# Attention in units of two token tiles, with scores made twice and values in column tiles

### What does this kernel compute?

```python
q = x @ Wq.T + bq; k = context @ Wk.T + bk; v = context @ Wv.T + bv      # split in 16 heads
scores = jnp.einsum('bhtd,bhcd->bhtc', q, k) / jnp.sqrt(d)
attn = jax.nn.softmax(scores, axis=-1)
out = jnp.einsum('bhtc,bhcd->bhtd', attn, v) @ Wo.T + bo
...
x = x + L0_xattn(layernorm(x), ctx)
x = x + L0_ffn(layernorm(x))        # 9 experts of width 704, gated, top 2
x = x + L1_xattn(layernorm(x), ctx) # causal mask
x = x + L1_ffn(layernorm(x))        # 8 experts of width 1024, given routes
```

### Which lines change?

A unit is now two tiles, 256 tokens, and all loops of attention are unrolled over 8 units. Scores are made twice. The first product (as before, tokens on partitions) serves the maxima alone. The negated maxima, as a high and a low part of 16 columns, are turned and put into rows 96 to 127 of the turned queries, and rows 96 to 127 of the keys pick a head's maximum. The second product has keys on partitions and 256 tokens as columns and gives score minus maximum; the exponential of it is the turned probability at once. Keys 122 to 153 of four heads share a product (`kz`). The values are 32-column weights for a pair of heads, four pairs into the four 32-partition column tiles of a bank; the sums come from the same product with ones. Reciprocals and inverse roots are Exp and Ln on ScalarE. Layer 1's mask is added by one more product with the identity. The attention takes more of the memory that early expert weights used: 3 experts instead of 5 (layer 0) and 3 instead of 5 (layer 1) are loaded ahead of their stage, and each tile of the first ones waits for its own expert's weights.

```diff
-                def probs_turned(i, g):
-                    ...
-                    pe.wait_ge(s["exped"], nth(L, i, NS, last_step(g)))
-                    turn(g, bT[g % 2]).then_inc(s["probsT_mm"], 1)
-                def weigh(i, g, b):
-                    ...
-                    for w in range(4 * g, 4 * g + 4):
-                        m = t.matmul(oacc[:, w // NW, :], vblk[:, b, w, :], probsT[:, w, :],
-                                     start=w % NW == 0, stop=w % NW == NW - 1)
+                def scores(u, i):
+                    x, j = divmod(i, NS)
...
+                    t.matmul(bS[n % 2][:, 0:HP * C], qT[0:PK, U % 3, j, x * P:(x + 1) * P],
+                             kblk[0:PK, u // UB, j].rearrange("p h c -> p (h c)"), start=True, stop=True
+                             ).then_inc(s["score_mm"], 1)
+                def maxima_turned(u):
...
+                    for x in range(UT):
+                        m = transpose(bT[:, x * P:(x + 1) * P], mhl[:, x, :])
+                def scores_turned(u, m):
...
+                    if n >= 2:
+                        pe.wait_ge(s["exped"], n - 1)
+                    for k in range(HP):
+                        dst = bE[n % 2][:, k * UN:(k + 1) * UN]
+                        more = masked_unit(L, u)
+                        if m < NS:
+                            i = t.matmul(dst, kblk[:, b, m, k, 0:P], qT[:, U % 3, m, :], start=True, stop=not more)
+                        else:
+                            g = HP * (m - NS) + k
+                            t.matmul(dst, kz[:, b, g], qT[:, U % 3, g, :], start=True, stop=False)
+                            g += NS // 2
+                            i = t.matmul(dst, kz[:, b, g], qT[:, U % 3, g, :], start=False, stop=not more)
+                        if more:
+                            i = t.matmul(dst, identr, maskM if m < NS else maskT, start=False, stop=True)
+                def weigh(u, a):
...
+                    for half in range(2):
+                        for k in range(HP + 1):
+                            for g in range(4):
+                                j = 4 * a + g
+                                if k < HP:
+                                    w, rows = (vX[:, b, j, k], onm[:, k])[half], probs[:, j, k * UN:(k + 1) * UN]
+                                else:
+                                    w, rows = (vt[:, b, j], ont[:, a])[half], probs[:, NS + g // 2, g % 2 * UN:(g % 2 + 1) * UN]
+                                m = t.matmul(bO[a][g * TC:(g + 1) * TC, half * UN:(half + 1) * UN], w, rows,
+                                             start=k == 0, stop=k == HP)
-                def exponent(i, j):
-                    ...
-                    for k in range(HP):
-                        ...
-                        m = a.activation(dst, src, ACT.Exp, bias=nmax[:, h:h + 1], accum_out=rsum[:, h:h + 1])
+                def exponent(u, m):
...
+                    a.activation(probs[:, m], bE[(ME * U + m) % 2][:], ACT.Exp).then_inc(s["exped"], 1)
+                def sums_ln(u, half):
...
+                    a.activation(recs[:, half], bO[half][:, UN:2 * UN], ACT.Ln).then_inc(s["ln_s"], 1)
+                def sums_out(u, half):
...
+                    a.activation(recs[:, half], recs[:, half], ACT.Exp, scale=-1.0).then_inc(s["recs_in"], 1)
```

More of the change, by code:

```diff
@@ L31 @@
 CL = C - P
+TC = 32
+C0 = C - TC
 SCALE = DH ** -0.5
@@ new lines, in program, with upper @@
+        qT = fast[:, KBLK + KZ:KBLK + KZ + QT].rearrange("p (u j n) -> p u j n", u=3, j=NS)
+        maskM, maskT = (fast[:, KBLK + KZ + QT + n * UN:KBLK + KZ + QT + (n + 1) * UN] for n in range(2))
+        identr = fast[:, FAST - P:FAST]
+        at = [ATT + FAST]
+        def upper(n):
+            at[0] += n
+            return arena[:, at[0] - n:at[0]]
+        vX = upper(VX).rearrange("p (b j h m) -> p b j h m", b=NB, j=NS, h=HP)
+        vt = upper(VT).rearrange("p (b j m) -> p b j m", b=NB, j=NS)
@@ L231, in wait_apart, with unit_at, pair_of_tiles, masked_unit @@
             eng.sem_inc(s["passed"], 1)
[L233 to L274, removed]
+        def unit_at(k, lag):
+            return k - lag if 0 <= k - lag < NU else None
+        def pair_of_tiles(u):
+            return X[:, UT * u:UT * (u + 1), :]
         def later(value):
             return not isinstance(value, int) or value > 0
+        def masked_unit(L, u):
+            return L == 1 and u % UB == 0
+        def routed(L, u):
+            return L == 0 or u is not None and u < UB
         def expert_tiles(eng, L, step):
             n = MT[L]
-            for i in range(4):
+            for i in range(ALONE):
                 step(i, i % 2, i > 0, True)
             rest = n - 2 - n % 2
-            with eng.Fori(4, rest, 2) as i:
+            with eng.Fori(ALONE, rest, 2) as i:
                 step(i, 0, True, True)
@@ L364, in ffn @@
                     sp.wait_ge(s["pad_done"], 16 * (E0 + E1))
-                sp.wait_ge(s["scattered"], 32 * (NT + L * T1))
+                for par in range(2):
+                    sp.wait_ge(s[f"scattered{par}"], 16 * UT * 2 * scatters(L, par))
                 sp.wait_ge(s[f"led{L}"], 1)
@@ new lines, in const @@
+            def const(m):
+                made[0] += 1
+                m.then_inc(s["consts"], 1)
+            for t, v in ((ident[:], 0.0), (zero, 0.0), (m48[:], 1.0), (ustrict[:], 1.0), (ones[:], 1.0),
+                         (eps[:], EPS), (cum[:], 0.0), (cum1[:], 0.0),
+                         (sel16[:], 0.0), (tail16[:], 1.0), (onm[:], 0.0)):
+                const(g.memset(t, v))
+            const(g.iota(iota[:], [[1, 64]], base=0, channel_multiplier=0, allow_small_or_imprecise_dtypes=True))
@@ L528, in attention @@
-                token_tiles(gp, body)
+                    causal_masks()
+                    gp.wait_ge(s["packed"], 32)
+                    gp.wait_ge(s["route_in"], 32)
+                    gp.wait_ge(s["kfed"], 2 * NB)
+                    g.tensor_tensor(bofb, bo, fb[:], ALU.add).then_inc(s["bofb_in"], 1)
+                    gather(1)
+                for k in range(FIRST + 1, LAST + 2):
+                    f, n, r = unit_at(k, -2), unit_at(k, -1), unit_at(k, 3 + (L == 0))
+                    if n is not None:
+                        for x in range(UT):
+                            q_low(n, x)
+                    if k == -1:
+                        add_bo(0)
+                        last_keys(0)
+                    if k == 0:
+                        last_keys(1)
+                    if r is not None and routed(L, r):
+                        scatter(r)
+                    if f is not None:
+                        if f == UB and L == 1:
+                            gp.wait_ge(s["bofb_in"], 1)
+                        add_bo(f)
+                    if L == 1 and unit_at(k, -3) is not None:
+                        gather(k + 3)
@@ L540, in _ @@
             results_out(gp, 0)
-            gp.wait_ge(s["route_in"], 32)
             attention(1)
+            gp.wait_ge(s["resid"], NT + TB)
+            gp.wait_ge(s["xn2s"], 2 * (NU + UB))
+            for u in range(UB):
+                g.tensor_tensor(pair_of_tiles(u), pair_of_tiles(u), fb[:].unsqueeze(1).broadcast_to((P, UT, D)),
+                                ALU.add).then_inc(s["fb_added"], 1)
             ffn(1)
@@ L597, in v_turned @@
[L597 to L615 removed]
+            last_turn = [None]
@@ new lines, in k_turned @@
+                def k_turned(b):
+                    pe.wait_ge(s["k_low"], L * NB + b + 1)
+                    for r in range(0, NS, KR):
+                        n = (L * NB + b) * ROUNDS + r // KR
+                        if n >= 2:
+                            pe.wait_ge(s["kblked"], n - 1)
+                        for j in range(r, min(r + KR, NS)):
+                            for part, rows in ((0, P), (1, CL)):
+                                at = (j - r) * C + part * P
+                                m = transpose(bE[n % 2][0:PK, at:at + rows],
+                                              khl[0:rows, b, part, HP * j:HP * j + HP].rearrange("p h r d -> p (h r d)"), rows)
+                        m.then_inc(s["kT_mm"], 1)
@@ new lines, in norm_turned, with queries @@
+                def norm_turned(u):
+                    U = NU * L + u
+                    pe.wait_ge(s["xn1"], 2 * U + 2)
+                    turn_free()
+                    for k in range(KC):
+                        for x in range(UT):
+                            at = (k * UT + x) * P
+                            m = transpose(bT[:, at:at + P], xn[:, x, k * P:(k + 1) * P])
+                    m.then_inc(s["xnT_mm"], 1)
+                    turned_by("xnT_cp", U + 1)
+                def queries(u, x):
+                    U, T = NU * L + u, NT * L + UT * u + x
+                    if x == 0:
+                        pe.wait_ge(s["xnT_cp"], U + 1)
+                    out_free()
@@ new lines, in output, with norm2_turned @@
```

(197 more changed lines are left out.)

1185 lines of the change are left out of this document (514 added, 671 removed).

### Where does the old version spend its time?

How to read it: one execution, slowest core, us unless ns; L and a number is a source line. 1 busy time by engine, 2 the same in 40 slices (tenths; PEclk the granted TensorE clock), 3 DMA queues, 4 the chain that set the end, 5 groups by cost and what they waited for, 6 DMA issues and landing times.

```text
span 1072.9 us, 19385 instructions
## 1 busy us (share of the span) xinstructions
PE 976.0 (91%) x5398; PEld 770.3 (72%) x5399; DVE 417.0 (39%) x1223; ACT 494.4 (46%) x1700; POOL 259.1 (24%) x361
## 2 busy tenths in 40 slices
PE   6799999995799999999999977999999899999980
PEld 4599899994566766666676655999899666676660
DVE  4367777774321111111111146777976300000002
ACT  2587777781122222222222235888889432323320
POOL 4224343332000000000000052566653100000015
PEclk9599999997799999999999985999999899999995
DMA  9800000000820000110002000553110151101103
GB/s 302 347 2 25 24 21 21 21 20 20 333 75 29 29 29 29 31 37 29 29 29 83 15 20 21 188 205 117 41 33 17 70 210 32 37 29 39 64 20 117
DMA packets 27118, 76.30 MB, mean 71 GB/s; under 512 B 5216, under 2 KB 16736, under 8 KB 23616
## 3 DMA queue, kind: packets, MB, share of 16 engines
q1 hardware_dynamic: 19440, 54.88, 13.9%
q0 software_dynamic: 7632, 20.85, 5.5%
HBM read 56.84 MB, written 18.87 MB: 71 GB/s over the span
## 4 chain that ended last, share of the span: by engine, by line
PE 64%; issue 10%; POOL 10%; ACT 7%; DVE 6%; DMA 2%; POOLq 0%; DVEq 0%; ACTq 0%; SPq 0%
PE bank L843 18%; PE bank L878 18%; PE bank L558 13%; PE bank L851 8%; ACT arena L967 5%; PE bank L683 4%; POOL rows L480 3%; POOL arena L548 1%; PE bank L662 1%; POOL rstd L441 1%; POOL rstd L472 1%; DVE nmax L1271 1%; POOL yt L451 1%; PE bank L640 1%; PE bank L706 1%
## 5 line engine op out<-in xcount | busy, mean ns | idle before, releaser
L843 PE MATMUL bank<-arena,xtT 128*128 (+1 forms) x640 | 204.4, 463 | 0.2 <-issue 0.2
L878 PE MATMUL bank<-arena,hidT 128*128 (+2 forms) x848 | 201.3, 384 | 1.1 <-ACT hidT L1093 1.1
L878 PEld LDWEIGHTS bank<-arena,hidT 128*128 128x128 f32 (+1 forms) x848 | 157.5, 189 | 50.2 <-issue 25.4
L967 ACT ACTIVATE arena<-bank,nmax 128x154 f32<-128x154 f32 x448 | 171.7, 396 | 35.6 <-DVE nmax L1271 34.8
L558 PE MATMUL bank<-ident,arena 128*128 128x128 f32 (+2 forms) x1040 | 171.5, 294 | 15.0 <-POOL arena L467 6.3
L683 PE MATMUL bank<-arena 128*128 128x128 f32 x1280 | 171.9, 278 | 2.1 <-DVE arena L1275 2.0
L683 PEld LDWEIGHTS bank<-arena 128*128 128x128 f32 x1280 | 160.8, 193 | 4.5 <-DVE arena L1275 2.5
L534 POOL DMA_DIRECT2D ffn<-yt x63 | 34.3, 544 | 510.4 <-DVE yt L1471 502.5
L558 PEld LDWEIGHTS bank<-ident,arena 128*128 128x128 f32 (+2 forms) x1040 | 131.5, 147 | 32.3 <-issue 12.1
L843 PEld LDWEIGHTS bank<-arena,xtT 128*128 128x128 f32 x640 | 116.5, 192 | 52.6 <-issue 2.3
L1471 DVE COPY yt<-bank 128x256 f32<-128x256 f32 x63 | 26.7, 424 | 258.2 <-PE bank L878 258.2
(11 more groups left out here) (159 smaller groups left out, 1050.3 us busy)
## 6 DMA issues: line engine op xcount, KB each, us to landing
arena<-in_u SPq DMA_DIRECT2D x16, 1024.0 KB
arena<-in_w SPq DMA_DIRECT2D x9, 1408.0 KB, 13.0
xt<-rows SPq DMA_DIRECT2D x63, 128.0 KB, 2.1
ffn<-yt POOLq DMA_DIRECT2D x63, 128.0 KB, 2.3
arena<-in_w SPq DMA_DIRECT2D x9, 768.0 KB, 14.5
rows<-hidT SPq DMA_DIRECT2D x17, 128.0 KB, 5.2
X<-in_x SPq DMA_DIRECT2D x1, 1920.0 KB, 7.7
pack<-in_pack SPq DMA_DIRECT2D x2, 897.0 KB, 5.1
```

Of the source, the lines that this page charges most:

```text
L843: m = t.matmul(mG[2 * half + w][:, 0:HALF0], xtT[:, u, k, :], arena[:, bass.ds(e * base + (w * KC + k) * F0 + half * HALF0, HALF0)], start ...
L878: m = t.matmul(mY[:, 0:D], hidT[0:n, c * P:(c + 1) * P], arena[0:n, bass.ds(e * base + second_at + c * D, D)], start=c == 0, stop=c == nk - 1)
L967: m = a.activation(dst, src, ACT.Exp, bias=nmax[:, h:h + 1], accum_out=rsum[:, h:h + 1])
```

### How fast was the old version?

| | |
|---|---|
| median of 3 runs | 1072.74 us |
| span of the profiled execution | 1072.9 us |
| TensorE (PE) busy | 976.0 us (91%) |
| TensorE weight loads (PEld) | 770.3 us (72%) |
| ScalarE (ACT) busy | 494.4 us (46%) |
| VectorE (DVE) busy | 417.0 us (39%) |
| GpSimd (POOL) busy | 259.1 us (24%) |
| attention of layer 0: first score product, last count product | 52.75 us, 264.82 us |
| attention of layer 1: first score product, last output product | 649.06 us, 849.32 us |
| 54 to 160 us: PE, ACT, DVE, POOL busy | 101.66, 84.60, 75.81, 39.74 us of 106 |
| granted TensorE clock 54 to 160 us, 30 to 54 us | 0.98; 0.50 to 0.51 |

### What was predicted before the run?

The prediction took TensorE's own stream to bound both attentions: 13.3 us plus 10.3 of value products make 23.6 in place of 25.8 per two tiles. With layer gains of about 17 and 11 us it gave 1038 us, 80% range 990 to 1078.

### Did it help?

Slower: a run takes 1.2% more time than it did.

The changed kernel has a median of 1087.47 us over 4 runs (1086.39 to 1088.04), beside 1073.09 us of the kernel before. The ratio is 1.012, 95% interval 1.0099 to 1.0142: 1.2% slower. The prediction was 1038 us, faster.

What follows compares the result with a forecast made beforehand.

Steps and rivals of the forecast that it cites:

- about 11 us shorter: Attention of layer 1: the forecast gain, beside about 17 us in layer 0.
- TensorE's own stream bounds the stage: Both attentions: TensorE, busy 101.66 of 106 us between 54 and 160 us, sets the time; 25.8 us for two tiles.
- 23.6 us for two tiles: Attention step of layer 0: TensorE's summed prices after the change, in place of 25.8 us.
- neither ScalarE nor VectorE takes over: Attention, per two tiles: ScalarE about 17 us and VectorE about 16, so neither becomes the bound.
- Only neighbouring column tiles overlap: Value products: two passes per tile issued in order, so 48 cost 10.3 us, against 20.6 one behind another.
- all four tiles side by side: Value products: full overlap of column tiles, 5.2 us for 48; TensorE needs 18.5 us per two tiles, kernel 997 us.
- The rest of the sum: Attention, two tiles on TensorE: what stays, the maxima and the new scores make about 13.3 us.
- the 0.15 of a pair: Score products on TensorE: price of one 308-column float32r product, 0.15 us.
- 17 us shorter: Attention of layer 0: the forecast gain, about 17 us.
- the draining: End of each attention: pipeline drains over three two-tile steps instead of two one-tile steps, about 20 us per layer against 12.
- the other variant: Both attentions: four column tiles fully overlapping, whole gain 76 us, kernel 997 us; the prediction leaned away from it.

### Why was the prediction wrong?

**The main cause.** The changed kernel is slower than the one before because TensorE, which sets the pace of most steps of both attentions, now has to wait for results that come back to it through VectorE and ScalarE. In the two attentions its busy time fell by 47 us, 17 of them in layer 1, and its idle time rose by 49. The part that an experiment shows is one wait: once per two-tile step TensorE stops until the maxima of the unit have been turned and copied by ScalarE, mostly 1.5 to 2.2 us, and in ten of eleven steps it then works for some 4 us at a mean clock of 0.50 to 0.64. With only two entries of TensorE's order swapped, so that value products (probabilities times values) fill the break, the kernel took 1067.05 us, 0.7% faster than the kernel before, against 1087.47 us, 1.2% slower. The swap took 13.1 us from layer 0 and 7.7 from layer 1; by busy and idle time, 12 us of it are products that are no longer slow and 9 are idle time. No other single edit turned the sign.

**What the swap leaves.** The swapped kernel is still 29 us above the forecast. Most of the miss lies in layer 1: its attention was forecast about 11 us shorter and was 17.3 us longer, and its entry, ahead of the first score product, took 7.6 us more. With the swap layer 1 and its entry are still 17.2 us longer than before. The first two steps of its attention in the changed kernel hold 23.5 idle us of TensorE in 38.5, where the first 21.0 us of the kernel before hold 5.3. No experiment removed these waits, so their cause is read from the trace and not shown.

**"TensorE's own stream bounds the stage."** It bounded the kernel before between 54 and 160 us (101.66 busy of 106 us). The prediction carried this over to the new order and took the length of a step as the sum of TensorE's prices, 23.6 us for two tiles, with every wait put at nothing. This is the step that failed. A step of layer 0 took 24.3 us, of which TensorE was busy 21.7, against 20.0 in the swapped kernel for the same work: 1.7 us is the half clock and 2.6 us are idle. That neither ScalarE nor VectorE takes over was true of their busy time in layer 0 (15.5 and 13.4 us per step) and said nothing of a chain through both: last maximum, split into two parts, transposes on TensorE, two copies of 1.0 us on ScalarE, and only then the bank for the next transposes. In layer 1 it was not true in every step: in its second step VectorE was busy 17.15 of 18.50 us and TensorE 12.58.

**Only neighbouring column tiles overlap, 10.3 us for 48 value products.** Wrong, and in the favourable direction. The 24 value products of half a unit took 2.73 us at full clock, 5.5 us for 48, close to the price that the prediction gave for all four tiles side by side (5.2). With the three products of a tile in a row they took 4.65 us for 24, and the kernel 1144.2 us. That two passes on one tile must hold up the next tile does not hold here. This error hid the first: by its own variant with four tiles side by side the prediction stood at 18.5 us per two tiles and 997 us, still further from what was measured.

**The rest of the sum, 13.3 us.** It measured 14.6 us at full clock (20.0 busy in the swapped kernel less 5.5). A 308-column score product standing between others mostly took 0.22 to 0.33 us to the next start, not the 0.15 of a pair.

**Layer 0.** Its step was forecast at 23.6 us and took 24.3. That is luck: the value products were 4.8 us too dear, and against them stand 1.3 us too little for the rest, 1.7 us of half clock and 2.6 us of idle time. The forecast of the layer, 17 us shorter against 15.1 measured, is luck twice. Eight units at 2.2 us less make 17.6 us, and the prediction itself puts the draining at 8 us more, which leaves 9.6 and not 17. The 76 us of the other variant do not follow either: eight units at 7.3 us less, less 8 us, are 50 us for one layer, about 100 for both.

**The start and the ends of layer 1.** The forecast gave layer 1 the same form as layer 0. Unrolled steps of two tiles made its start coarse: the first 20.0 us held 2.4 us of TensorE's work. VectorE waited 10.5 us for an inverse root that stood behind ScalarE's copies of the rows that pick a head's maximum and of the mask, then 8.3 us for gathers that GpSimd issued only then. With these copies moved to a later place the kernel took 1085.44 us, no clear gain, and with the combining of the gathered rows moved behind the maxima 1093.08 us; the waits came back at other places. What the entry, the mask and the gathers each cost stays open.

The Trainium skill, "TensorEngine Tiling (Array Packing)", section "Key Properties", says that tiles operate independently and can work in parallel; the trace agrees, with 10.3 us of products in 2.73. The Trainium skill, "TensorE: Matmul & The Clock Gate", Part 1, describes the array's clock as having two levels, half and full; windows of this kernel lie at both, 0.50 in the first 20 us of layer 1 and 1.00 in most of layer 0 outside the stretches behind the breaks.

### What carries over to other kernels?

A busy sum gives the length of a step only if the engine that sets the pace never has to wait for a round trip through the others. Write down, for the new order, what stands behind each result that returns to it, and put independent work there. A break on TensorE can be charged twice, once as idle time and once in the clock behind it: the swap that fills it was worth 20 us here, beside the 41 us by which TensorE's busy time in the whole kernel had fallen. When a wait is moved by reordering one in-order engine, look for it in the next step before counting the gain. And when a layer has work of its own (here a mask, gathers and an entry), price it apart from the layer that was read.

### What did the runs show of the hardware?

- Products with 32 weight columns each, in four column tiles, run side by side even as float32 products of two instructions each: 48 instructions that would take about 0.215 us each one behind another took 2.73 us, 3.8 at a time.
- The order of the tiles may be poor and some of this stays: with six instructions of a tile in a row, 4.65 us, 2.2 at a time. There, a product with the ones as weights starts ahead of value products that stand before it in the program (142.52 before 142.70).
- In ten of eleven steps a break of 1.5 us or more was followed by a mean granted clock of 0.50 to 0.64 over 4 us, and the 24 value products there took 3.7 to 5.1 us in place of 2.73. It did not follow every time: behind a break of 2.00 us in the changed kernel, and behind one of 1.77 us that came after 16 idle transposes (1.9 us), the clock stayed at 1.00.
- In three steps of layer 0 the 16 idle transposes kept the clock at 1.00; with them two of the steps were 1.6 and 1.7 us shorter in spite of the added work, and one 0.2 us longer.
